# Two-layer graph kernel: adjacency, x and first weights laid out by the host, two scalings exchanged between engines, one block for both layers, the first layer unrolled

## The chip, the cores and the metric

The kernel runs on one core of one Trainium2 chip. The metric is the device time of one execution in microseconds; lower is better. Three executions of the kernel before took 1162.37 to 1163.65 us, median 1163.1. A separate profiled execution took 1164.62 us, of which the span from the first to the last instruction is 1162.8.

## The reference

Sixteen independent graphs of 512 nodes with 128 features, and an integer adjacency matrix for each, pass through two layers.

```python
def L0(x, adj):                       # graph attention twice, then feed-forward
    def gat(h, W, a):
        Wh = h @ W
        e = leaky_relu(Wh @ a[:F] + swap(Wh @ a[F:]), 0.2)
        att = softmax(where(adj > 0, e, -9e15), axis=1)    # over the rows
        return att @ Wh
    h = layernorm(x + gat(gat(x, W1, a1), W2, a2), g1, b1)
    return layernorm(h + relu(h @ w_ff1 + b_ff1) @ w_ff2 + b_ff2, g2, b2)

def L1(x, adj):                       # 8 heads of 16, one value matrix per relation
    q, k = heads(x @ Wq + bq), heads(x @ Wk + bk)
    attn = softmax(q @ k.T / 4)
    out = sum(attn * (adj == r) @ heads(x @ Wv[r] + bv[r]) for r in range(4))
    x = layernorm(x + merge(out) @ Wo + bo)
    return layernorm(x + gelu(x @ W1 + b1) @ W2 + b2)
```

The adjacency of the data drawn here holds only 0 and 1. The kernel has a shorter path for the second layer for this case and a general one for other codes.

## The kernel before, in words

Each engine's stream of instructions is written out by hand; the order in the program is the order on the engine, and semaphores join the streams. There are two blocks, one after the other: `graph_layer` computes L0 for all sixteen graphs (called batches) and leaves its results in SBUF (`xs`); `attention` computes L1. Between them all engines finish the first block.

`Preparation` (L50) loads the weights. The first layer's W1, W2 and their vectors come in six DMAs on ScalarE's queue (L86 to L91), TensorE turns both matrices, ScalarE copies them, and two small products give `wcat` = [W1 W2 | W1 W2 a2 | W1 a1 ...], with which one product per chunk of x (`x_weights`, L546) gives a batch's values and both score vectors. `vector_late` (L167) is a chain on VectorE that splits the value biases of the second layer into three bf16 parts; it comes before VectorE's first step. Wq and Wk are loaded as they are and reordered by ScalarE in step 3 (`scalar_late`).

The first layer is a pipeline over batches. `steps` (L456) runs sixteen steps: four written out, ten in a loop of five passes of two, two written out; a `tail` drains the pipeline. In step t four batches are at work:

- batch t begins: SyncE loads x (twice: `x_in` to be turned, `xs` as the residual) and the adjacency as int32, 1 MB. GpSimd's `encode` (L469, run one step ahead) clamps the adjacency to -1..4 in four instructions, one per chunk of 128 rows, reading with a stride of four words and writing bf16 `code`; TensorE turns it in sixteen 128x128 pieces into PSUM (`turn_codes`), ScalarE casts it from there to int8 `codes` (L712). TensorE turns x (`turn_x`), ScalarE copies it to `x_t` (L723). VectorE's `edges` (L1016) makes the mask `no_edge` from `codes`, `see` (L935) collects which codes occur.
- batch t-1 does its first attention: `spread_row` puts one score vector along the free axis, ScalarE's `lower` (L822) multiplies it by 0.2, VectorE's `leak` and `mask` (L865, L870) build the scores, ScalarE's `exps` the exponentials with their sums, VectorE's `invert` their reciprocals, GpSimd's `scale_x` (L1060) scales the values of the batch to `xw_n`, TensorE's `round_one` multiplies, ScalarE's `keep_hw` (L809) copies the result to `hw`.
- batch t-2 does its second attention in the same way (`scale_hw`, `round_two`), then `add_x`, `norm_stats(0)`, ScalarE's `rstds(0)` (the root, as an exponential of a logarithm) and VectorE's `norm_finish` (L920): four instructions that subtract the mean and multiply by the root, one per 128 columns.
- batch t-3 goes through the feed-forward part and the second norm, whose scaling ScalarE does (`centre`, L828, with a shift that VectorE's `norm_shift` computes), and ends in `keep_x` (L816).

The orders that matter below are VectorE's and ScalarE's within a step:

```python
# VectorE (L950)
scores(1, t-2); scores(0, t-1) with invert(1, t-2) and add_h(t-3) inside
norm_stats(1, t-3); invert(0, t-1); edges(t); norm_shift(t-3)
add_x(t-2); norm_stats(0, t-2); norm_finish(t-2); see(t)
# ScalarE (L701)
lower(1, t-2); lower(0, t-1); keep_h(t-3); cast of codes(t)
hidden and exps(1, t-2); copy of x_t(t); exps(0, t-1); copies of s1 and xw (t)
rstds(1, t-3); centre(t-3); rstds(0, t-2); keep_hw(t-1); keep_x(t-3); copy of s2 (t)
```

In the tail, the first queries and keys of the second layer are computed beside the last batches, and the first 24 peaks (row maxima of its scores, `peak` L304, `most` L314) on TensorE and VectorE. A flag (`general`) says whether other codes than 0 and 1 occur; at the head of the second block each engine waits for it, reads it into a register and branches (`both_paths`, L1202).

Of the kernel before, what the change touches and what calls it, by code (L numbers as in the profile page):

```python
# [6 lines left out]
BF16 = mybir.dt.bfloat16  # L7
# [6 lines left out]
P = 128  # L14
# [35 lines left out]
class Preparation:  # L50
# [3 lines left out]
    def __init__(self, nc, z, w, io, keep, sb, banks, lent):  # L54
        def sem(name):
            return keep.enter_context(nc.semaphore("prep_" + name))

        D, R = z.D, z.R
        self.nc, self.z, self.w, self.banks = nc, z, w, banks
        self.raw1, self.raw2 = sb("raw1", [P, D]), sb("raw2", [P, D])  # L60
        self.raw1_t, self.raw2_t = sb("raw1_t", [P, D]), sb("raw2_t", [P, D])
        self.a1_in, self.a2_in, self.a2 = sb("a1_in", [P, 2]), sb("a2_in", [P, 2]), sb("a2", [P, 2])
        self.right = sb("right", [P, D + 4])
# [6 lines left out]
        self.turned, self.copied, self.mult, self.wcat_ready = sem("turned"), sem("copied"), sem("mult"), sem("wcat_ready")  # L70
# [5 lines left out]
        raw1, raw2, a1_in, a2_in, rows = self.raw1, self.raw2, self.a1_in, self.a2_in, self.rows  # L76
# [3 lines left out]
        def by_place(v):  # L80
            return v.rearrange("(h d) -> d h", h=HEADS)

        self.wqk = [sb(f"wqk{n}", [P, D]) for n in range(2)]
        self.reordered = sem("reordered")

        self.loads = [  # L86
            (raw1[:, :], io["L0_gnn_W1"]), (raw2[:, :], io["L0_gnn_W2"]),

            (a2_in[:, 0:1], io["L0_gnn_a2"][D:2 * D, :]), (a2_in[:, 1:2], io["L0_gnn_a2"][0:D, :]),
            (a1_in[:, 0:1], io["L0_gnn_a1"][D:2 * D, :]), (a1_in[:, 1:2], io["L0_gnn_a1"][0:D, :]),  # L90
        ]  # L91
# [7 lines left out]
            (self.wqk[0][:, :], io["L1_gnn_Wq"]), (self.wqk[1][:, :], io["L1_gnn_Wk"]), (w["wo"][:, :], io["L1_gnn_Wo"]),  # L99
# [26 lines left out]
    def scalar(self, act):  # L126
        D, banks = self.z.D, self.banks
        for dst, src in self.loads:
            act.dma_start(dst, src).then_inc(self.loaded, 16)
        self.nc.scalar.preload_act_table_set("natural_log_exp_and_others")  # L130

        act.wait_ge(self.loaded, 16 * len(self.loads))
# [3 lines left out]
        act.wait_ge(self.turned, 1)  # L136
        act.copy(self.raw1_t[:, :], banks[0][:, 0:D]).then_inc(self.copied, 1)
        act.copy(self.raw2_t[:, :], banks[1][:, 0:D]).then_inc(self.copied, 1)
        act.copy(self.right[:, 0:D], self.raw2[:, :]).then_inc(self.copied, 1)
# [6 lines left out]
    def scalar_late(self, act):  # L146

        for n, name in enumerate(("wq", "wk")):
            act.copy(self.w[name][:, :].rearrange("p (d h) -> p h d", h=HEADS),
                     self.wqk[n][:, :].rearrange("p (h d) -> p h d", h=HEADS)).then_inc(self.reordered, 1)  # L150

    def tensor(self, pe):
        D, banks, ident = self.z.D, self.banks, self.w["ident"]
        pe.wait_ge(self.ident_made, 4)
        pe.wait_ge(self.loaded, 16 * len(self.loads))
        pe.transpose(banks[0][:, 0:D], self.raw1[:, :], ident[:, :])
        pe.transpose(banks[1][:, 0:D], self.raw2[:, :], ident[:, :]).then_inc(self.turned, 1)
        pe.wait_ge(self.copied, 3)
        pe.wait_ge(self.vectors_scaled, 4)
        pe.matmul(banks[2][:, 0:2], self.raw2_t[:, :], self.a2[:, :], start=True, stop=True).then_inc(self.mult, 1)  # L160
        pe.wait_ge(self.copied, 4)
        pe.matmul(banks[3][:, 0:D + 4], self.raw1_t[:, :], self.right[:, :], start=True, stop=True).then_inc(self.mult, 1)
# [202 lines left out]
def graph_layer(nc, z, w, io, xs, codes, other, general, flagged, shared, first_qk, sem_b, keep):  # L365
# [5 lines left out]
    with ExitStack() as ctx:  # L371
# [1638 lines left out]
```

## Time and profile before

| what | value |
|---|---|
| median of three runs | 1163.1 us |
| profiled execution, own time | 1164.62 us |
| its span | 1162.8 us |
| TensorE, matmuls | 1064.1 us busy (92%) |
| VectorE | 945.6 us busy (81%) |
| ScalarE | 733.2 us busy (63%) |
| GpSimd | 625.3 us busy (54%) |
| mean granted TensorE clock, share of full | 0.973 |

The first layer takes the first 402 us or so of the span, the second the rest. A row of the profile in order of time gives the start in us from the span's start, the duration, the engine, the line of the kernel, the operation and its tiles, the number of instructions merged into it, and in brackets the idle time before it with what ended that. Durations of neighbouring instructions can overlap a little, since an instruction's end is counted to its last write.

### The profile page before, as it was taken

What the parts mean: (1) busy time and instruction counts of PE and PEld (TensorE: products, weight loads), DVE (VectorE), ACT (ScalarE), POOL (GpSimd) and SP (SyncE); (2) the same over time, 40 slices, a digit from 0 to 9 for tenths busy, and PEclk for the clock granted to TensorE, in tenths of its full rate; (3) what the DMA queues carried; (4) which work ended last, traced back from release to release, by engine and by line L of the source; (5) the groups of instructions that cost most, each with busy time, mean ns of one, the idle gap of its engine ahead of it and who ended that gap; (6) DMA issues with size and microseconds to landing.
All of it is one profiled execution on the core that took longest, in us unless ns stands there. A gap on an engine that the chain in (4) does not pass through costs nothing. (4 is left out here: it accounts for less than half of the span.)

```text
span 1162.8 us, 21550 instructions
## 1 busy us (share of the span) xinstructions
PE 1064.1 (92%) x6087; PEld 515.9 (44%) x6087; DVE 945.6 (81%) x2278; ACT 733.2 (63%) x1339; POOL 625.3 (54%) x522
## 2 busy tenths in 40 slices
PE   3599999999989599999999999999999999999995
PEld 2576766767756223333333333333333333244442
DVE  5589999999996678888888888889888888748777
ACT  2568778787785465656665666566656665654442
POOL 3342432423312078888878887888788887700000
PEclk8699999999999889999999999999999999999998
DMA  4413112131104033314330433043304320000000
GB/s 147 132 55 109 56 62 100 54 108 54 55 33 141 18 104 106 100 34 120 104 99 32 118 104 99 32 118 104 99 32 118 104 78 1 1 10 28 36 36 36
DMA packets 49552, 86.62 MB, mean 74 GB/s; under 512 B 8919, under 2 KB 35927, under 8 KB 44378
## 3 DMA queue, kind: packets, MB, share of 16 engines
q1 hardware_dynamic: 46586, 85.59, 24.0%
q10 hardware_dynamic: 2912, 0.40, 0.2%
q8 instruction: 23, 0.38, 0.1%
q14 instruction: 31, 0.25, 0.1%
HBM read 52.12 MB, written 29.36 MB: 70 GB/s over the span
## 5 line engine op out<-in xcount | busy, mean ns | idle before, releaser
L1581 DVE TENSOR_REDUCE top<-b_peak 128x1 f32<-128x512 f32 x488 | 320.3, 685 | 75.2 <-PE b_peak L1264 73.4
L1426 ACT ACTIVATE b_prob<-b_score 128x1024 f32<-128x1024 f32 x256 | 257.9, 1026 | 156.8 <-PE b_score L1279 111.5
L1769 POOL TENSOR_TENSOR b_picked<-b_prob,mask 128x512 f32<-128x512 f32 x192 | 233.9, 1239 | 61.9 <-ACT b_prob L1426 48.7
L1769 POOL TENSOR_TENSOR b_picked<-b_prob,b_mask 128x512 f32<-128x512 f32 x185 | 226.3, 1244 | 55.6 <-ACT b_prob L1426 45.0
L1058 POOL TENSOR_TENSOR a_hw_n<-a_hw,a_inv 128x512 f32<-128x512 f32 x16 | 16.7, 1042 | 173.2 <-DVE a_inv L902 90.1
L1264 PE MATMUL b_peak<-b_k_stack,b_q_stack 96*128 96x512 bf16 x256 | 98.4, 384 | 6.8 <-DVE top L1581 6.4
L1264 PE MATMUL b_peak<-shared 96*128 96x512 bf16 x232 | 90.4, 391 | 10.4 <-issue 6.5
L845 ACT ACTIVATE a_att<-a_att,a_least 128x512 f32<-128x512 f32 x128 | 91.4, 717 | 9.1 <-DVE a_least L874 9.1
L874 DVE CUSTOM_DVE_ANT_0 a_att<-a_att,a_no_edge 128x512 f32<-128x512 f32 x128 | 86.8, 696 | 0.0
L475 POOL TENSOR_SCALAR a_code<-a_adj_in 128x512 bf16<-128x512 int32 x64 | 73.1, 1143 | 18.4 <-DMA a_adj_in<-in_adj 13.4
L1279 PE MATMUL b_score<-shared 98*128 98x512 bf16 x256 | 77.8, 385 | 0.0
L1279 PE MATMUL b_score<-b_q_stack,b_k_stack 98*128 98x512 bf16 x256 | 76.2, 379 | 0.0
L605 PE MATMUL a_pair<-a_xw_n,a_att 128*128 128x130 f32 x512 | 63.9, 285 | 11.2 <-POOL a_xw_n L1064 11.2
L1264 PEld LDWEIGHTS b_peak<-b_k_stack,b_q_stack 96*128 96x128 bf16 x256 | 24.6, 96 | 102.1 <-DVE top L1581 61.8
L1306 PE MATMUL b_o_ps<-b_picked,b_dval 128*32 128x512 f32 x512 | 68.2, 604 | 1.6 <-DVE b_picked L1595 1.6
L1886 ACT ACTIVATE shared<-b_score,bff 128x512 f32<-128x512 f32 x48 | 33.0, 687 | 56.9 <-PE b_score L1848 56.8
L579 PE MATMUL a_mid<-a_h_t,wff 128*128 128x512 f32 x128 | 62.6, 609 | 6.7 <-ACT a_hid L839 5.6
L1306 PE MATMUL b_o_ps<-b_prob,b_val 128*32 128x512 f32 x512 | 67.1, 595 | 1.5 <-ACT b_o_t L1437 0.5
L1306 PE MATMUL b_o_ps<-b_picked,dval 128*32 128x512 f32 x512 | 68.2, 605 | 0.0
L1306 PE MATMUL b_o_ps<-b_prob,val 128*32 128x512 f32 x512 | 67.0, 595 | 1.0 <-ACT b_o_t L1437 0.3
L605 PEld LDWEIGHTS a_pair<-a_xw_n,a_att 128*128 128x128 f32 x512 | 61.5, 198 | 13.6 <-issue 13.6
L595 PE MATMUL a_turn<-a_hw_n,a_att 128*128 128x128 f32 x512 | 63.7, 286 | 4.1 <-POOL a_hw_n L1058 4.1
(240 smaller groups left out, 2019.9 us busy)
## 6 DMA issues: line engine op xcount, KB each, us to landing
a_adj_in<-in_adj SPq DMA_DIRECT2D x16, 1024.0 KB, 5.0
scratch<-shared SPq DMA_DIRECT2D x32, 384.0 KB, 2.6
shared<-scratch SPq DMA_DIRECT2D x16, 768.0 KB, 6.9
scratch<-shared SPq DMA_DIRECT2D x32, 256.0 KB, 2.1
b_q_stack<-scratch SPq DMA_DIRECT2D x8, 768.0 KB, 5.5
b_k_stack<-scratch SPq DMA_DIRECT2D x8, 768.0 KB, 8.3
a_x_in<-in_x SPq DMA_DIRECT2D x16, 256.0 KB, 2.7
xs<-in_x SPq DMA_DIRECT2D x16, 256.0 KB, 5.2
```

The costliest lines, as they stand in the source:

```text
L475: eng.tensor_scalar(code[:, c, :].rearrange("p (k q) -> p k q", k=C), adj_in[:, c, :].rearrange("p (q k) -> p k q", k=C), CODE_HI, CODE_LO ...
L579: pe.matmul(mid[f % 2][:, :], w["wff1"][0][:, f * P:(f + 1) * P], h_t[:, :], start=True, stop=True).then_inc(mid_done, 1)
L595: mm = pe.matmul(turn[:, ic * D:(ic + 1) * D], att[1][:, jc, ic * P:(ic + 1) * P], hw_n[:, jc, :], start=(jc == 0), stop=(jc == C - 1))
L605: mm = pe.matmul(pair[:, ic // 2, at:at + D + 2], att[0][:, jc, ic * P:(ic + 1) * P], xw_n[:, jc, :], start=(jc == 0), stop=(jc == C - 1))
L845: act.activation(att[k][:, c, :], att[k][:, c, :], ACT.Exp, bias=least[k][:, c:c + 1], scale=-1.0, accum_out=total[k][:, c:c + 1]).then_in ...
L874: dve.tensor_tensor_reduce(att[k][:, c, :], att[k][:, c, :], no_edge[par][:, c, :], 1.0, HIGHEST, ALU.add, ALU.min, least[k][:, c:c + 1]). ...
L1264: pe.matmul(peak[hh % 2][:, :], q_stack[par][0:K, h, c * P:(c + 1) * P], k_stack[par][0:K, h, :], start=True, stop=True).then_inc(sem("pea ...
L1279: mm = pe.matmul(score[u][:, k, :], k_stack[par][:, h, c * P:(c + 1) * P], q_stack[par][:, h, :], start=True, stop=True)
L1306: mm = pe.matmul(o_ps[32 * hh:32 * hh + 32, :], v[:, c, GH * g + hh, :], src[:, hh, :], start=(c == 0 and rel is None), stop=(c == C - 1 a ...
L1426: act.activation(prob[s % 2][:, 2 * u:2 * u + 2, :], score[u][:, :, :], ACT.Exp, scale=float(DH) ** -0.5).then_inc(sem("exp_ready"), 1)
L1581: dve.tensor_reduce(top[g][:, hh, c:c + 1], peak[hh % 2][:, :], AX.X, ALU.max, negate=True).then_inc(sem("peak_read"), 1)
L1769: pool.tensor_tensor(picked[(NR * s + rel) % 2][:, hh, :], prob[s % 2][:, hh, :], m, ALU.mult).then_inc(sem("picked_pool"), 1)
```

## The change

The host lays out four things before the launch: the adjacency turned, in the order in which it lies in SBUF; x turned, as a second input beside x; W1 and W2 turned, W2 and the vectors in one array `first`; Wq and Wk with their columns reordered. In the kernel the turns and copies that did this fall away: `turn_codes`, the cast of `codes`, `turn_x`, the copy to `x_t`, the turns and copies of the first weights, `scalar_late`. `encode` now reads four contiguous rows and writes int8 `codes` directly, and waits, from step 1 on, until `scaled[0]`, that is until VectorE's new `scale_rows` has run. The first adjacency is loaded in four pieces.

Three tasks change engines: the scaling of the first attention's values goes from GpSimd (`scale_x`, one instruction) to VectorE (`scale_rows`, four); the copy to `hw` goes from ScalarE to VectorE (`keep_hw`, now last in VectorE's step); the scaling of the first norm goes from VectorE (`norm_finish`) to ScalarE (`finish`, four), with a shift that VectorE computes (`first_shift`). `norm_stats` is split into statistics and means (`norm_mean`), with the inversion between them.

All sixteen steps are written out. Both layers stand in one block, so engines pass from one to the other alone; each reads the flag within the tail, and the branch uses the register. In the tail the last four peaks come before the last batch's turn, and the flag is computed earlier.

```diff
         def steps(eng, step):
-            for t in range(4):
+            for t in range(B):
                 if t == 3:
                     eng.wait_ge(prep.late_loaded, 16 * len(prep.late_loads))
-                step(t, t % 2, True, t >= 1, t >= 2, t >= 3, True)
-            with eng.Fori(2, B // 2 - 1) as half:
...
+                step(t, t % 2, True, t >= 1, t >= 2, t >= 3, t < B - 1)
         def encode(eng, b, chunks):
...
-                eng.tensor_scalar(code[:, c, :].rearrange("p (k q) -> p k q", k=C),
-                                  adj_in[:, c, :].rearrange("p (q k) -> p k q", k=C),
-                                  CODE_HI, CODE_LO, ALU.min, ALU.max).then_inc(code_ready, 1)
+                eng.tensor_scalar(codes[:, b, c, :], adj_in[:, c, :], CODE_HI, CODE_LO, ALU.min, ALU.max).then_inc(code_ready, 1)
...
             def step(t, par, begin, first, second, feed, more):      # TensorE
                 if second:
                     spread_row(1, t - 2)
+                if begin:
+                    x_weights(t)
                 if feed:
                     turn_h(t - 3)
-                if begin:
-                    turn_codes(t)
-                    turn_x(t)
...
             def step(t, par, begin, first, second, feed, more):      # ScalarE
...
-                if begin:
-                    act.wait_ge(code_turned, t + 1)
-                    act.copy(codes[:, t, :, :], code_ps[:, :, :]).then_inc(codes_kept, 1)
...
                 if second:
                     rstds(0, t - 2)
-                if first:
-                    keep_hw(t - 1)
+                    finish(t - 2)
                 if feed:
                     keep_x(t - 3)
...
+            def finish(b):
+                act.wait_ge(shift0_ready, b + 1)
+                for c in range(C):
+                    last = act.activation(y[0][:, c, :], y[0][:, c, :], ACT.Identity, bias=shift0[:, c:c + 1],
+                                          scale=rstd[0][:, c:c + 1])
+                last.then_inc(norm_ready, 1)
...
+            def first_shift(b):                                      # VectorE
+                dve.wait_ge(norm_ready, b)
                 dve.wait_ge(rstd_ready[0], b + 1)
+                dve.scalar_tensor_tensor(out=shift0[:, :], in0=mv[0][:, :, 0], scalar=-1.0, in1=rstd[0][:, :],
+                                         op0=ALU.mult, op1=ALU.mult).then_inc(shift0_ready, 1)
+            def scale_rows(b):
+                dve.wait_ge(hw_done, b)
+                dve.wait_ge(inv_ready[0], b + 1)
                 for c in range(C):
+                    last = dve.tensor_scalar(xw_n[:, c, :], xw[:, b, c, 0:D + 2], inv[0][:, c:c + 1], None, ALU.mult)
+                last.then_inc(scaled[0], 1)
...
                 if first:
                     invert(0, t - 1)
+                    scale_rows(t - 1)
+                if feed:
+                    norm_mean(1, t - 3)
                 if begin:
                     edges(t, par)
...
                     norm_stats(0, t - 2)
-                    norm_finish(t - 2)
+                    norm_mean(0, t - 2)
                 if begin:
                     see(t)
+                if second:
+                    first_shift(t - 2)
+                if first:
+                    keep_hw(t - 1)
...
                 if second:                                           # GpSimd
                     scale_hw(t - 2)
-                if first:
-                    scale_x(t - 1)
                 if more:
+                    if first:
+                        pool.wait_ge(scaled[0], t)
                     encode(pool, t + 1, range(C))
```

## Rows read from the trace of the kernel before

**Rows 1.** The page, second part: busy tenths and TensorE's granted clock, 40 slices.
```profile
PE   3599999999989599999999999999999999999995
DVE  5589999999996678888888888889888888748777
PEclk8699999999999889999999999999999999999998
```

**Rows 2.** Timeline of VectorE, 120 to 170 us: one step. Start, duration, engine, line, operation.
```profile
128.93 1.41 DVE L867 SCALAR_TENSOR_TENSOR a_att<-a_row,a_hw,a_low 128x512 f32<-128x512 f32 x2
...
140.01 0.89 DVE L911 BATCH_NORM_STATS2 a_stats<-a_mid 128x6 f32<-128x128 f32 x4
...
141.35 0.14 DVE L902 RECIPROCAL a_inv<-a_total 128x4 f32<-128x4 f32 x1
141.46 1.23 DVE L1020 TENSOR_SCALAR a_no_edge<-codes 128x2048 bf16 x1
142.61 1.01 DVE L932 SCALAR_TENSOR_TENSOR a_shift<-a_mv,a_rstd 128x4 f32<-128x4 f32 x1
143.54 0.68 DVE L1033 TENSOR_TENSOR a_y<-a_turn,xs 128x512 f32<-128x512 f32 x1
...
146.43 2.63 DVE L925 TENSOR_SCALAR a_y<-a_y,a_mv,a_rstd 128x128 f32<-128x128 f32 x4 [0.78 <-ACT a_rstd L858]
148.97 0.68 DVE L940 TENSOR_TENSOR a_seen<-a_seen,codes 128x512 int32<-128x512 int32 x1
149.86 1.41 DVE L867 SCALAR_TENSOR_TENSOR a_att<-a_row,a_hw,a_low 128x512 f32<-128x512 f32 x2 [0.21 <-ACT a_low L826]
```

**Rows 3.** Timeline of ScalarE, 120 to 170 us: the same step.
```profile
140.85 0.19 ACT L845 ACTIVATION_READ_ACCUMULATOR a_att<-a_att,a_least 128x1 f32 x1
...
143.72 1.51 ACT L833 ACTIVATE a_y<-a_mid,a_shift,a_rstd 128x128 f32<-128x128 f32 x4 [1.64 <-DVE a_shift L932]
...
147.66 0.59 ACT L813 COPY a_hw<-a_pair 128x520 f32<-128x520 f32 x1 [1.38 <-PE a_pair L605]
148.19 0.78 ACT L819 ACTIVATE xs<-a_mid,columns 128x512 f32 x1
...
149.11 1.09 ACT L826 ACTIVATE a_low<-a_row 128x512 f32<-128x512 f32 x2
```

**Rows 4.** Timelines of GpSimd: the same step, and the tail (325 to 425 us).
```profile
141.75 1.85 POOL L1064 TENSOR_TENSOR a_xw_n<-shared,a_inv 128x520 f32<-128x520 f32 x1 [3.10 <-issue]
143.69 4.76 POOL L475 TENSOR_SCALAR a_code<-a_adj_in 128x512 bf16<-128x512 int32 x4
...
351.17 1.05 POOL L1064 TENSOR_TENSOR a_xw_n<-shared,a_inv 128x520 f32<-128x520 f32 x1 [3.37 <-issue]
```

**Rows 5.** Timeline of VectorE in the tail, 325 to 425 us, where GpSimd encodes nothing.
```profile
334.05 1.12 DVE L925 TENSOR_SCALAR a_y<-a_y,a_mv,a_rstd 128x128 f32<-128x128 f32 x4 [0.78 <-ACT a_rstd L858]
...
356.13 0.16 DVE L932 SCALAR_TENSOR_TENSOR a_shift<-a_mv,a_rstd 128x4 f32<-128x4 f32 x1 [0.76 <-ACT a_rstd L858]
```

**Rows 6.** Timeline of all engines, 0 to 45 us: GpSimd's first instructions.
```profile
0.24 0.10 POOL L2000 MEMSET const-float32-0.0<- 128x1 f32 x1 [0.24 <-issue]
...
1.55 0.29 POOL L122 CAST ident_b<-ident 128x128 bf16<-128x128 f32 x1
...
1.92 0.53 POOL L124 MEMSET bias<- 128x512 bf16 x1
```

**Rows 7.** Timeline of all engines, 0 to 45 us: the first batch's first attention.
```profile
33.29 0.18 DVE L902 RECIPROCAL a_inv<-a_total 128x4 f32<-128x4 f32 x1 [6.70 <-ACT a_att L845]
...
35.63 6.82 PE L605 MATMUL a_pair<-a_xw_n,a_att 128*128 128x130 f32 x32 [3.09 <-POOL a_xw_n L1064]
...
44.67 0.75 DVE L867 SCALAR_TENSOR_TENSOR a_att<-a_row,a_hw,a_low 128x512 f32<-128x512 f32 x1 [8.63 <-ACT a_low L826]
```

**Rows 8.** Timeline of VectorE, 325 to 425 us: the seam between the two layers.
```profile
399.22 0.69 DVE L317 TENSOR_REDUCE top<-a_turn 128x1 f32<-128x512 f32 x1 [2.87 <-PE a_turn L311]
...
407.69 0.69 DVE L1581 TENSOR_REDUCE top<-b_peak 128x1 f32<-128x512 f32 x1 [5.98 <-PE b_peak L1264]
```

More of the change, by code:

```diff
@@ L144, in scalar @@
         act.wait_ge(self.consts_made, 1)
[L146 to L150, printed above, removed]
     def tensor(self, pe):
-        D, banks, ident = self.z.D, self.banks, self.w["ident"]
-        pe.wait_ge(self.ident_made, 4)
[L155 to L162, printed above, removed]
+        D, banks = self.z.D, self.banks
+        pe.wait_ge(self.vectors_scaled, 4)
+        pe.matmul(banks[2][:, 0:2], self.w2_t, self.a2[:, :], start=True, stop=True).then_inc(self.mult, 1)
+        pe.wait_ge(self.copied, 1)
+        pe.matmul(banks[3][:, 0:D + 4], self.w1_t, self.right, start=True, stop=True).then_inc(self.mult, 1)
+        pe.wait_ge(self.ident_made, 4)
     def vector(self, dve):
@@ L504, in _ @@
             ident, ident_b = w["ident"], w["ident_b"]
-            def turn_x(b):
-                pe.wait_ge(x_loaded, 16 * b + 16)
-                if not (isinstance(b, int) and b < 3):
-                    pe.wait_ge(summed[0], b - 2)
-                for c in range(C):
-                    mm = pe.transpose(turn[:, c * P:(c + 1) * P], x_in[:, c, :], ident[:, :])
-                mm.then_inc(x_turned, 1)
             def turn_h(b):
@@ L709, in step @@
                     keep_h(t - 3)
-                if begin:
-                    act.wait_ge(code_turned, t + 1)
-                    act.copy(codes[:, t, :, :], code_ps[:, :, :]).then_inc(codes_kept, 1)
-                if feed:
-                    hidden(t - 3, 0)
-                for f in range(C):
-                    if feed and f + 1 < FC:
-                        hidden(t - 3, f + 1)
-                    if second:
-                        exps(1, t - 2, ((0,), (1, 2), (3,), ())[f])
-                if begin:
-                    act.wait_ge(xw_done, t)
-                    act.wait_ge(x_turned, t + 1)
-                    act.copy(x_t[:, :], turn[:, :]).then_inc(x_t_ready, 1)
-                if first:
-                    exps(0, t - 1, range(C))
                 if begin:
@@ L733, in step @@
                 if feed:
+                    hidden(t - 3, 0)
+                for f in range(C):
+                    if feed and f + 1 < FC:
+                        hidden(t - 3, f + 1)
+                    if second:
+                        exps(1, t - 2, ((0,), (1, 2), (3,), ())[f])
+                if first:
+                    exps(0, t - 1, range(C))
+                if feed:
                     rstds(1, t - 3)
@@ L807, in keep_h @@
                                scale=w["col"]["L0_gnn_g_ln1"]).then_inc(h_t_ready, 1)
-            def keep_hw(b):
-                if not (isinstance(b, int) and b == 0):
-                    act.wait_ge(scaled[1], b)
-                act.wait_ge(hw_done, b + 1)
-                act.copy(hw[:, :, :].rearrange("p (a c) d -> p a (c d)", a=2),
-                         pair[:, :, 0:2 * (D + 2)]).then_inc(hw_ready, 1)
+            def finish(b):
+                act.wait_ge(shift0_ready, b + 1)
+                for c in range(C):
+                    last = act.activation(y[0][:, c, :], y[0][:, c, :], ACT.Identity, bias=shift0[:, c:c + 1],
+                                          scale=rstd[0][:, c:c + 1])
+                last.then_inc(norm_ready, 1)
             def keep_x(b):
@@ L988, in tail @@
                 norm_stats(0, B - 2)
-                norm_finish(B - 2)
+                norm_mean(0, B - 2)
+                first_shift(B - 2)
+                keep_hw(B - 1)
                 first_qk.remainder(dve, row[0][:, :], 1, 0)
```

209 lines of the change are left out of this document (111 added, 98 removed).

## The prediction

> **What bounds the kernel now.** I read the page's forty slices first [rows 1]: TensorE and VectorE are both near full from the third slice on, so busy shares can't say which of them sets the pace of the first layer; the first two slices also run at a lowered TensorE clock. So I took one step of the layer (one batch) in order of time, engine by engine. VectorE's step runs from its first score at 128.93 to the next first score at 149.86: a period of 20.93 us [rows 2]. Between these stand almost no gaps. But the step is not VectorE's own: follow the chain that ends in 149.86. The scores and masks of the older and the newer batch last to 140.01; ScalarE's last exponential is read out at 140.85 + 0.19 [rows 3]; VectorE inverts the sums at 141.35; GpSimd scales the rows from 141.75 for 1.85; TensorE's round then ends in the copy of `hw` at 147.66; that copy, two short ones and `lower` at 149.11 lead to the score at 149.86 [rows 2 to 4]. Both chains, VectorE's instructions and this circle over four engines, need the same 20.9 us; shortening one alone gives nothing.
>
> A third thing is in these rows. The one-step subtraction `norm_shift`, 128x4, takes 1.01 at 142.61 [rows 2], and 0.16 where GpSimd is idle [rows 5]. It ends when GpSimd's scaling ends (143.60) and before GpSimd's next start. The four scalings of the norm take 2.63 under GpSimd's encoding [rows 2, 4] and 1.12 without it [rows 5]. In the other direction, GpSimd's scaling needs 1.85 beside VectorE's `edges` and 1.05 alone [rows 4]. So certain VectorE instructions and GpSimd's exclude each other, one whole instruction at a time, and take turns. The sum from PSUM (143.54, 0.68) ran beside GpSimd's encoding unharmed [rows 2, 4].
>
> **The change, step by step (steps 3 to 14, twelve of them).** Times are from the step's first score, in us.
>
> Up to the inversion nothing of VectorE's changes: the masks end at 11.08, the last exponential is out at 12.1, the inversion (now ahead of the means, whose 0.3 it used to stand behind) comes at 12.2. Then `scale_rows`: four 128x130 scalings. The nearest row is the norm's four at 128x128, 1.12 alone; with 0.15 for the inversion they end at 13.5. TensorE can begin its round then instead of at GpSimd's end, 143.60 or 14.7: 1.2 us gained on that circle. TensorE also loses the turns of adjacency and x, ScalarE the cast and the copy behind them: all of it time that VectorE's step covers, so nothing is booked for them in these steps.
>
> Now VectorE's own tail. GpSimd's encoding waits for `scaled[0]`, so it starts 0.25 after 13.5 (141.75 followed the inversion's end by 0.26). `edges` is issued there too, behind the four means (0.3): a tie at 13.75. What does one of the four encodings cost? Before, 1.16 each with its gaps, reading with a stride of four words [rows 4]; now it reads in order and writes bytes. No row shows that. A fill of 512 columns that reads nothing took 0.53 and the old row is the upper end, 1.16. The nearest row is the cast, which reads in order: 128 columns in 0.29, of which 0.10 is the smallest memset's time, so 4 x 0.19 + 0.10 = 0.86 for 512 [rows 6]. I take 0.86.
>
> With `edges` first it runs 13.75 to 14.9. GpSimd's first encoding, held till then, runs to 15.76 and holds `norm_shift` to 15.95; the second runs beside the sum, the statistics and the means, which need 2.1 from issue to end (143.54 to 146.43 less the 0.78 wait) and end at 18.05; the third ends at 17.7, the fourth at 18.6, and `see`, which reads two SBUF tensors, waits for it and ends at 19.25. `first_shift` follows, to 19.4 (the root is ready 0.78 after the means, 18.83). If the encoding wins the tie, the same count ends at 19.8.
>
> Then comes the wait that the change adds. The four norm scalings moved to ScalarE wait for `first_shift`, and ScalarE works in order: behind them stand `keep_x`, the copy of s2 and, in the next step, `lower`, on which VectorE's first score waits. Four scalings cost 1.51 in the nearest row (`centre`, from PSUM; from SBUF 1.3 to 1.8 bounds it), `keep_x` to `lower` 0.92, `lower` to the score 0.75 [rows 2, 3]; with 0.1 to start, 3.3. `keep_hw` on VectorE (0.6 as ScalarE had it) and the turn of that row (0.7) lie beside this. VectorE, which used to do the norm in that stretch, has nothing: about 2.4 us idle per step. Next score: 19.4 + 3.3 = 22.7, less about 0.2 that overlapping starts give back: 22.5. The step is 1.6 longer, 12 x 1.6 = +19.
>
> The ends: an encoding at 0.53 gives `first_shift` at 18.7 and a step longer by 0.8 (+10); at 1.16 it ends at 20.5 and the step is longer by 2.7 (+32). If GpSimd held nothing, the chain is 13.75 + 1.15 + 0.13 + 2.1, root 0.78, shift 0.15, then 3.3: 21.35, still 0.4 longer (+5). TensorE loses work in these steps and is no bound in any of them.
>
> On the encoding the Trainium skill (GPSIMD Engine Reference, Performance pitfalls for Q7 kernels) says that int32 reads more than two elements apart cost about half as much again per element. By that the encoding falls from 1.13 to an estimated 0.75, the step is 1.2 longer and the sum some 5 us lower; no row here shows it.
>
> **The start.** VectorE sat idle for 6.70 before the first inversion at 33.29, waiting for exponentials [rows 7]; these stood on ScalarE behind the cast and the copy of the second batch. With those gone the exponentials follow the masks, which ended at 33.29 - 6.70 = 26.59; the inversion comes about 1.05 later (as in the steady step, 140.01 to 141.04): 5.65 gained, and 0.95 more since 2.34 from inversion to TensorE becomes 1.4. In all -6.6, carried through steps 1 and 2, where TensorE's rounds at a lowered clock (6.82; the clock line of [rows 1] has a 6 there) stay. Earlier weights and adjacency in four pieces give nothing further: the first scores stand behind VectorE's chain on the value biases, itself behind a load issued after the adjacency, and the second encoding may now fall into that chain. Ends 0 and -9.
>
> **The last batches and the seam.** Twice in the tail the norm lies open: 0.15 + 0.1 + 1.51 for 1.12, and once `keep_hw` and the later `lower` too: +2. The last four peaks no longer stand behind TensorE's wait for the last norm: -2.9 [rows 8]. Reading the flag on VectorE between them costs something that no row shows alone: between 0 and the whole 5.98 of the seam; I take 1, since the seam holds a read, a jump and the code's arrival. Of those 5.98, the block's end and the read go: -2 (ends 0 and -5). Together -2. Step 15 has no encoding: +0.4. For the loop nothing is booked: no gap of VectorE in the step stands at its turn.
>
> **Sum:** -6.6 + 19 + 0.4 - 2 = +11 on the profiled execution's 1164.6, so 1175.6; the shown runs' median stands 1.5 below that execution, so 1174.
>
> **Rivals.**
> 1. Forecast, 1174: chance 0.45.
> 2. The encoding stays at its old price: +32 in place of +19: 1187. For it: two operations and a conversion per element stay. Against it: the cast's row. 0.17.
> 3. The other side, faster: GpSimd doesn't hold VectorE in these steps, because shorter encodings fall into the sum and the statistics, which it doesn't disturb. Then +5: -6.6 + 5 + 0.4 - 2 = -3, so 1160. It decides when each encoding is below about 0.5 or the exclusion spares `edges`. For it: the sum at 143.54; against it: the 1.01 of `norm_shift`. A larger seam or start would add up to 5. 0.20.
> 4. The start doesn't gain: the second encoding, now early, holds VectorE's bias chain and the first masks by what ScalarE gives back: +18, 1181. Against it: VectorE waited 6.70 there. 0.18.
>
> **The numbers.** A measurement here can't tell less than 0.2%, about 2.3 us. The third case centres just below that border, so most of it and a little of the first give faster 0.20; the border itself 0.11; slower 0.69. The range 1158 to 1188 holds the third and second cases' centres and leaves out a tenth on each side; the likeliest case's own is 1166 to 1182.
>
> **What would show it.** Right: VectorE idle about 2.4 before the first score of a step, released by `lower`; four ScalarE scalings right behind `first_shift`; `norm_shift` still near 1 us; the period near 22.5; the first inversion near 27. Wrong: a period at or below 20.9, an encoding near 1.13 or 0.5, or no wait before the first score.

## The result: 0.3% faster where a loss was forecast, and the profile after

The changed kernel takes 1159.68 us (median of 7; 1159.17 to 1160.75) against 1163.1 for the kernel before in the same set: ratio 0.9973, 95% interval 0.9963 to 0.9982. A second set gave 1159.59 against 1162.37, ratio 0.9979, 0.9968 to 0.9989. Forecast was 1174; the true sign had a chance of 0.20. The profiled execution took 1159.68, with a span of 1157.9, 4.9 below the span before.

The page after, second part, answers to [rows 1]: busy tenths and granted clock in 40 slices.

```profile
PE   2688888888887799999999999999999999999995
DVE  5688788888886678887888888888888888748777
PEclk9899999999999799999999999999999999999998
```

The first two slices have a granted clock of 9 and 8 where before had 8 and 6, and VectorE is less full in the first layer (8 and 7 where 9 stood): it stands idle for longer, and it spends less time in held instructions, which count as busy. An instruction is called held here when its duration is longer than in rows where GpSimd is idle, because an instruction of GpSimd has to end first. How much each stage gave or took is read at four points: the first score of step 3 and of step 15, the first score of the tail, and TensorE's first peak of the second layer.

| stretch | before | after | difference | forecast |
|---|---|---|---|---|
| start to the first score of step 3 | 66.27 | 56.68 | -9.6 | -6.6 |
| steps 3 to 14 | 250.48 | 254.89 | +4.4 | +19 |
| step 15 | 20.73 | 20.76 | 0.0 | +0.4 |
| tail and seam | 69.56 | 67.88 | -1.7 | -2 |
| second layer to the end of the span | 755.76 | 757.69 | +1.9 | 0 |
| sum | 1162.8 | 1157.9 | -4.9 | +11 |

Of the error of 16, the steps make 14.6. They are read first. Timeline of VectorE after, one step from its first score at 120.93, answers to [rows 2].

```profile
133.24 0.88 DVE L892 TENSOR_SCALAR a_xw_n<-shared,a_inv 128x130 f32<-128x130 f32 x4
134.32 1.19 DVE L1009 TENSOR_SCALAR a_no_edge<-codes 128x2048 bf16<-128x2048 int8 x1
135.43 0.57 DVE L905 SCALAR_TENSOR_TENSOR a_shift<-a_mv,a_rstd 128x4 f32<-128x4 f32 x1
135.92 0.68 DVE L1022 TENSOR_TENSOR a_y<-a_turn,xs 128x512 f32<-128x512 f32 x1
...
138.05 0.66 DVE L913 TENSOR_TENSOR a_seen<-a_seen,codes 128x512 int32<-128x512 int32 x1
138.87 0.16 DVE L885 SCALAR_TENSOR_TENSOR a_shift<-a_mv,a_rstd 128x4 f32<-128x4 f32 x1 [0.16 <-ACT a_rstd L816]
138.97 0.70 DVE L899 COPY a_hw<-a_pair 128x520 f32<-128x520 f32 x1
142.10 1.41 DVE L825 SCALAR_TENSOR_TENSOR a_att<-a_row,a_hw,a_low 128x512 f32<-128x512 f32 x2 [2.43 <-ACT a_low L784]
```

Timelines of ScalarE and GpSimd after, the same step, answer to [rows 3, 4].

```profile
139.07 1.65 ACT L770 ACTIVATE a_y<-a_y,a_shift,a_rstd 128x128 f32<-128x128 f32 x4 [0.31 <-DVE a_shift L885]
140.62 0.76 ACT L777 ACTIVATE xs<-a_mid,columns 128x512 f32<-128x512 f32 x1
...
141.37 1.07 ACT L784 ACTIVATE a_low<-a_row 128x512 f32<-128x512 f32 x2
```

```profile
134.34 3.73 POOL L452 TENSOR_SCALAR codes<-a_adj_in 128x512 int8<-128x512 int32 x4 [3.74 <-DVE a_xw_n L892]
```

The idle 2.43 ahead of the score, released by `lower`, and the four scalings right behind `first_shift` are as forecast; from the end of `first_shift` (139.03) to the score is 3.1. What differs is where that end lies: 18.1 after the step's first score, not 19.4. `norm_shift` still waits (0.57), but `see` runs in 0.66, as it does undisturbed, and the period is 21.17, not 22.5.

The encoding's price alone is in the group of its line after.

```profile
L452 POOL TENSOR_SCALAR codes<-a_adj_in x64: 614/614/2404, 5.3 to 306.9; 128x512 int8<-128x512 int32 x64
```

The three figures are shortest, median and longest. The median is 0.614; the first of each step is a held one (1.65 in the step above, the longest 2.40).

The start after, timelines of VectorE and TensorE, answers to [rows 7].

```profile
24.44 0.68 DVE L832 CUSTOM_DVE_ANT_0 a_att<-a_att,a_no_edge 128x512 f32<-128x512 f32 x1
...
26.17 0.18 DVE L860 RECIPROCAL a_inv<-a_total 128x4 f32<-128x4 f32 x1 [1.05 <-ACT a_att L803]
26.46 0.88 DVE L892 TENSOR_SCALAR a_xw_n<-shared,a_inv 128x130 f32<-128x130 f32 x4
```

```profile
27.49 5.72 PE L575 MATMUL a_pair<-a_xw_n,a_att 128*128 128x130 f32 x32 [12.38 <-DVE a_xw_n L892]
```

The masks of the first batch end at 25.1 (26.59 before), the inversion follows 1.05 behind the last of them as forecast, and TensorE starts 1.32 after the inversion (2.34 before).

The seam after, timeline of VectorE, answers to [rows 8].

```profile
395.50 0.68 DVE L296 TENSOR_REDUCE top<-a_turn 128x1 f32<-128x512 f32 x1
400.85 0.69 DVE L1577 TENSOR_REDUCE top<-b_peak 128x1 f32<-128x512 f32 x1 [4.67 <-PE b_peak L1256]
```

### The profile page after: what moved, and what is told of

Read it like the earlier page. It is cut to its first block and busy times, and to the rows that moved or that the text cites. A ratio compares the mean times of both kernels' runs of the same rounds, so it can differ in the third digit from the quotient of the medians.

```text
span 1157.9 us, 20509 instructions
## 1 busy us (share of the span) xinstructions
PE 1037.3 (90%) x5765; PEld 486.5 (42%) x5765; DVE 927.8 (80%) x2310; ACT 712.7 (62%) x1350; POOL 579.8 (50%) x506
## 5 line engine op out<-in xcount | busy, mean ns | idle before, releaser
L452 POOL TENSOR_SCALAR codes<-a_adj_in 128x512 int8<-128x512 int32 x64 | 56.5, 883 | 69.7 <-DVE a_xw_n L892 55.1
L825 DVE SCALAR_TENSOR_TENSOR a_att<-a_row,a_hw,a_low 128x512 f32<-128x512 f32 x64 | 46.4, 746 | 34.7 <-ACT a_low L784 34.7
L575 PE MATMUL a_pair<-a_xw_n,a_att 128*128 128x130 f32 x512 | 62.0, 280 | 13.2 <-DVE a_xw_n L892 13.2
```

The lines of the kernel that those rows point to most:

```text
L452: eng.tensor_scalar(codes[:, b, c, :], adj_in[:, c, :], CODE_HI, CODE_LO, ALU.min, ALU.max).then_inc(code_ready, 1)
L575: mm = pe.matmul(pair[:, ic // 2, at:at + D + 2], att[0][:, jc, ic * P:(ic + 1) * P], xw_n[:, jc, :], start=(jc == 0), stop=(jc == C - 1))
```

## The experiments

Each is the changed kernel with one edit, unless its text says otherwise; the diffs show the lines within a step, and the tail has the same edit where it has the same lines. "Step" is the time from the first score of a step to the next in the steady stretch, read in the trace of each run.

### slow_encode: the encoding's old price

```diff
-  eng.tensor_scalar(codes[:, b, c, :], adj_in[:, c, :], ...
+  eng.tensor_scalar(codes[:, b, c, :].rearrange("p (k q) -> p k q", k=C),
+                    adj_in[:, c, :].rearrange("p (q k) -> p k q", k=C), ...
...
```

The host's order of the adjacency is changed to match, so the codes are the same.

> The changed kernel with one thing taken back: the host lays each chunk of the adjacency so that GpSimd's encoding reads with a stride of four words again; all else as after. Theory A (the turn-taking with VectorE is as the prediction had it, only the price of an encoding was mis-sized): one encoding undisturbed goes from 0.61 back to about 1.13 us; the first one, held beside edges, ends about 0.5 later, norm_shift is held by as much, first_shift comes 0.6 to 1.7 later, the step goes from 21.2 to 21.8 to 22.9 and the time from 1160 to 1167 to 1180. Theory B (nothing of the step hangs on the encoding; the step is set elsewhere): the same longer encodings, but a step of 21.2 and 1160 within 2.

Measured: 1176.82, ratio 1.0109 (1.0092 to 1.0126), step 22.54. First the group of the encoding's line, then VectorE's and GpSimd's timelines in a step that began at 127.08.

```profile
L452 POOL TENSOR_SCALAR codes<-a_adj_in x64: 1078/1133/2897, 5.2 to 325.4; 128x512 int8<-128x512 int32 x64
```

```profile
141.59 1.06 DVE L905 SCALAR_TENSOR_TENSOR a_shift<-a_mv,a_rstd 128x4 f32<-128x4 f32 x1
...
144.70 0.90 DVE L913 TENSOR_TENSOR a_seen<-a_seen,codes 128x512 int32<-128x512 int32 x1
145.52 1.03 DVE L885 SCALAR_TENSOR_TENSOR a_shift<-a_mv,a_rstd 128x4 f32<-128x4 f32 x1
...
149.62 1.41 DVE L825 SCALAR_TENSOR_TENSOR a_att<-a_row,a_hw,a_low 128x512 f32<-128x512 f32 x2 [2.46 <-ACT a_low L784]
```

```profile
140.49 6.04 POOL L452 TENSOR_SCALAR codes<-a_adj_in 128x512 int8<-128x512 int32 x4 [3.74 <-DVE a_xw_n L892]
```

With the median at 1.13, `norm_shift` waits for the first encoding (1.06), `see` for the third (0.90 for 0.66), and the small `first_shift`, 128x4, for the fourth (1.03 for 0.16). It ends 19.5 after the score; 3.1 later comes the next. Theory A holds and B falls: the encoding's duration decides the step, and with its old price the change would have been a loss of 1.1%. The taking of turns is also plain: `see` slipped in between the third and the fourth. And the read order is what sets the price, not the type written: in the kernel before, which reads with the same stride and writes bf16, the median is 1.118.

### gate_shift: the encodings moved behind norm_shift

```diff
-  if first: pool.wait_ge(scaled[0], t)
+  if t >= 3: pool.wait_ge(shift_ready, t - 2)
+  elif first: pool.wait_ge(scaled[0], t)
   encode(pool, t + 1, range(C))
```

> The changed kernel with GpSimd's encodings held until norm_shift has run instead of until scale_rows has. Theory A (taking turns, one instruction at a time): norm_shift falls from 0.57 to 0.16; the four encodings end about 0.9 later; see waits for the third and first_shift for the fourth, so first_shift ends where it does now and the step stays at 21.2 within 0.2. Theory B (only the large edges is in the way of an encoding, and see and first_shift aren't held): the step is shorter by the 0.4 of norm_shift, 20.8, the time 1155.

Measured: 1156.67 in one execution, step 20.97. Timelines of VectorE and GpSimd.

```profile
135.73 0.15 DVE L905 SCALAR_TENSOR_TENSOR a_shift<-a_mv,a_rstd 128x4 f32<-128x4 f32 x1
...
137.93 0.71 DVE L913 TENSOR_TENSOR a_seen<-a_seen,codes 128x512 int32<-128x512 int32 x1
138.76 0.37 DVE L885 SCALAR_TENSOR_TENSOR a_shift<-a_mv,a_rstd 128x4 f32<-128x4 f32 x1
```

```profile
136.10 3.01 POOL L452 TENSOR_SCALAR codes<-a_adj_in 128x512 int8<-128x512 int32 x4 [5.21 <-DVE a_shift L905]
```

Between the two theories. `norm_shift` gives back its 0.4; `see` came just as the third encoding ended and lost only 0.05, where theory A had it wait longer; `first_shift` waited 0.2 for the fourth, which ends at 139.11. So half of the 0.4 stays. Both instructions stand in turn with the encodings, as A says; the tie went better than it said.

### lower_first: the norm's scaling behind lower

```diff
 lower(0, t - 1)
 if feed:
+    finish(t - 3)
     keep_h(t - 3)
...
 rstds(0, t - 2)
-finish(t - 2)
```

> The changed kernel with ScalarE's four norm scalings (finish) put behind the next step's two lower instructions, directly ahead of keep_h that needs their turned result. Theory A (the step's end is the wait that the change added: first_shift, finish 1.65, keep_x 0.76, lower): lower is then held only by keep_hw and the turn of its row, near 140.45 on the old count, the first score comes 1.0 earlier, the step is 20.2 and the time 1160 - 13 = 1147. Theory B (another circle is as long: norm, turn, feed-forward, sum): the idle stretch ahead of the first score shrinks, but the same time comes back as a wait of VectorE for the feed-forward sum or of ScalarE for the masks; step 21.2, time 1160 within 2.

Measured: 1200.75, ratio 1.0308 (1.029 to 1.0326), step 23.9. Neither theory has it: the first wait shrinks as A said, and in the middle of the step comes another that is longer than B allowed. Timelines of VectorE, ScalarE and TensorE, and the stretch of the feed-forward part by busy times (the column behind GpSimd's is the granted clock).

```profile
155.66 1.41 DVE L826 SCALAR_TENSOR_TENSOR a_att<-a_row,a_hw,a_low 128x512 f32<-128x512 f32 x2 [1.60 <-ACT a_low L785]
...
167.51 0.18 DVE L861 RECIPROCAL a_inv<-a_total 128x4 f32<-128x4 f32 x1 [3.46 <-ACT a_att L804]
```

```profile
155.90 1.64 ACT L771 ACTIVATE a_y<-a_y,a_shift,a_rstd 128x128 f32<-128x128 f32 x4
158.43 0.78 ACT L764 ACTIVATE a_h_t<-a_out,columns 128x512 f32<-128x512 f32 x1 [0.89 <-PE a_out L496]
```

```profile
159.26 5.40 PE L548 MATMUL a_mid<-a_h_t,wff 128*128 128x512 f32 x8 [0.95 <-ACT a_h_t L764]
```

```profile
157.70:165.00 7.30, 6.35 (x14) 2.73 (x15) 6.35 (x15) 4.26 (x9) 0.00 (x0) 0.77 0.56 202
```

The scaling is the head of a second circle: its turn on TensorE, `keep_h`, the feed-forward products, `hidden`, and behind `hidden` on ScalarE the exponentials of the second attention, for whose inversion VectorE waits 3.46. TensorE, idle 1.95 and 0.95 around the turn, then runs its eight products in 5.40 at a granted clock of 0.77 of full over this stretch; in the changed kernel the same eight took 3.95 at 1.00. That is 1.45 of the 2.7 by which the step is longer. So `finish` is on two paths at once, to `lower` and to the feed-forward part, and neither of the two places tried serves both.

### norm_vector: the norm's scaling back on VectorE, behind keep_hw

```diff
-  if second: first_shift(t - 2)      # and finish(t - 2) on ScalarE
   if first: keep_hw(t - 1)
+  if second: norm_finish(t - 2)
```

> The changed kernel with the first norm's scaling back on VectorE (norm_finish, four instructions, behind keep_hw); first_shift falls away. Theory A (the scaling on ScalarE is what stands ahead of lower): VectorE's 2.4 idle are filled with 1.1 to 1.3 of scalings, lower follows the turn of keep_hw's row, the first score comes about 1.0 earlier; step 20.2, time 1147. Theory B (another circle binds): step 21.2, time 1160 within 2. If the encoding held the scalings as before the change (2.63), the gain would be gone as well, but with scalings of over 0.5 each.

Measured: 1141.19, ratio 0.9812 (0.9796 to 0.9829), step 20.10. It beats both kernels. Timeline of VectorE.

```profile
134.45 0.70 DVE L904 COPY a_hw<-a_pair 128x520 f32<-128x520 f32 x1
135.06 1.11 DVE L883 TENSOR_SCALAR a_y<-a_y,a_mv,a_rstd 128x128 f32<-128x128 f32 x4
136.74 1.41 DVE L822 SCALAR_TENSOR_TENSOR a_att<-a_row,a_hw,a_low 128x512 f32<-128x512 f32 x2 [0.57 <-ACT a_low L781]
```

Theory A by the trace: the four scalings take 1.11, unheld, in the time that VectorE spent waiting, and 0.57 of idle remains. Against the changed kernel, steps 3 to 15 gain 14.1, and the stretch from the tail's first score to the first peak of the second layer, which theory A left out, shrinks by 3.8, from 67.88 to 64.05. Together 18, as the medians have it (18.5). That is what moving this one task cost the change.

### layout_only: all three exchanged tasks back

The edit: `scale_rows` is replaced by GpSimd's `scale_x`, VectorE's `keep_hw` by ScalarE's, `finish` and `first_shift` by `norm_finish` ahead of `see`; the means stand behind their statistics again, and the encoding has no wait of its own.

> The changed kernel with the three exchanged tasks back where they were (values scaled on GpSimd, hw copied by ScalarE, norm scaled on VectorE in its old place, means directly behind their statistics); the host's layout, the one block and the written-out steps stay. Theory A (the layout and the start bring the gain, the exchanges cost some tenths of a us a step): the circle over GpSimd's scaling keeps the step at 20.8 to 20.9, the start keeps 6 to 9 of its gain, the seam its 1 to 3: 1153 to 1157, some 3 to 7 below after. Theory B (the exchanges are what lets the start and the steps gain): slower than after by 3 to 10.

Measured: 1151.69, ratio 0.989 (0.9874 to 0.9907), step 20.75; the first score of step 3 at 58.48, 7.8 before that of the kernel before. Theory A, 1.3 below its range. The step is set by GpSimd's scaling, as in the kernel before: timelines of GpSimd and TensorE.

```profile
133.49 1.85 POOL L1055 TENSOR_TENSOR a_xw_n<-shared,a_inv 128x520 f32<-128x520 f32 x1 [2.96 <-issue]
```

```profile
135.49 3.82 PE L575 MATMUL a_pair<-a_xw_n,a_att 128*128 128x130 f32 x32 [0.54 <-POOL a_xw_n L1055]
```

So the layout, the one block and the written-out steps bring 1.1% without the exchanges, and the exchanges together cost about 8 us of that by the medians. At the first score of step 3 the changed kernel is 1.8 ahead of this trace (56.68), but five traces whose instructions are the same up to there lie between 56.09 and 57.93, so most of the 1.8 can be scatter.

### nv_scale_pool, nv_keep_act, nv_gate: what bounds norm_vector

These three change `norm_vector`. The first puts the scaling of the values back on GpSimd, the second the copy to `hw` back on ScalarE behind `rstds(0)`, the third adds the edit of gate_shift.

> norm_vector with the scaling of the first attention's values back on GpSimd (one instruction) in place of VectorE's four. Theory A (this exchange brings something: GpSimd's scaling falls beside edges and TensorE's first round waits for it): a scaling of 1.5 to 1.9 beside edges, the round starts 0.5 to 1 later, step 20.5 to 21, start of step 2 about 1 later. Theory B (the round waits for the second round anyway): step 20.1 within 0.1.

Measured: 1142.94 in one execution, step 20.10; the first score of step 2 at 36.55 (35.21). Timelines of GpSimd and VectorE.

```profile
130.38 1.05 POOL L1057 TENSOR_TENSOR a_xw_n<-shared,a_inv 128x520 f32<-128x520 f32 x1 [2.70 <-issue]
```

```profile
130.04 0.18 DVE L857 RECIPROCAL a_inv<-a_total 128x4 f32<-128x4 f32 x1 [0.24 <-ACT a_att L800]
130.28 0.38 DVE L877 BATCH_NORM_AGGREGATE a_mv<-a_stats 128x2 f32<-128x6 f32 x4
130.58 1.94 DVE L1012 TENSOR_SCALAR a_no_edge<-codes 128x2048 bf16<-128x2048 int8 x1
```

Theory B for the step; the start is 1.3 later, which is within that point's scatter (35.01 to 36.55 in the eight traces whose instructions are the same up to there). GpSimd takes its turn first here (1.05, undisturbed) and `edges` is the one held (1.94): the means stand between the inversion and `edges` now, while in layout_only `edges` followed at once and GpSimd was held (1.85). By these two traces it is the 0.3 of means moved between that brought something, not the change of engine; no run moves the means alone.

> norm_vector with the copy to hw back on ScalarE, behind rstds(0). Theory A (this exchange changes nothing once the norm is on VectorE: the copy ends as early on either engine, and keep_x and the short copy behind it still end before the turned row is read): step 20.1 within 0.15. Theory B: the copy pushes keep_x and lower back by its 0.6, step 20.7.

Measured: 1140.95 in one execution, step 19.98. Theory A.

> norm_vector (norm scaled on VectorE behind keep_hw; measured 1141.2, step 20.10) with GpSimd's encodings held until norm_shift has run, so that norm_shift costs 0.16 in place of 0.56. Theory A (what is late next is TensorE's circle: feed-forward sum, turn, second round, first round, keep_hw, turn, lower): VectorE reaches keep_hw 0.4 earlier, but TensorE's round ends no earlier; the step stays at 20.1 within 0.1, 1141 within 2. Theory B (VectorE's own chain still sets the step): 19.7, and 1136.

Measured: 1141.9, ratio 0.9827 (0.9811 to 0.9844), step 20.11. Timeline of VectorE.

```profile
131.01 0.15 DVE L910 SCALAR_TENSOR_TENSOR a_shift<-a_mv,a_rstd 128x4 f32<-128x4 f32 x1
...
134.30 0.70 DVE L904 COPY a_hw<-a_pair 128x520 f32<-128x520 f32 x1 [0.37 <-PE a_pair L575]
```

Theory A: `norm_shift` is down to 0.15, and the 0.4 comes back as a wait of `keep_hw` for TensorE's first round, which itself follows the second round without a gap. By this trace TensorE's circle is the next bound.

### two_blocks, loop, whole_first: the terms outside the steps

The first gives each layer its own block again, with the flag read at the head of the second; the second has `with eng.Fori(2, B // 2 - 1) as half:` around steps 4 to 13 on all engines but GpSimd; the third loads the first adjacency in one transfer, behind x.

> The changed kernel with the two layers in two blocks again: every engine finishes the first block, and waits for the flag, reads it and branches at the head of the second. All else, the early computation of the flag and the order of the last peaks too, as after. Theory A (the term of the sum for the seam, 2 gained, 1 paid for the read between the peaks): the gap on VectorE from the last peak of the first layer to the first of the second grows from 4.67 to about 6; time 1161 to 1162. Theory B (the seam is the arrival of the second layer's code and the first products, whatever the block): gap within 0.3 of 4.67, time 1160 within 1.

Measured: 1162.8, ratio 0.9996 (0.9987 to 1.0005). Timeline of VectorE.

```profile
403.66 0.69 DVE L1575 TENSOR_REDUCE top<-b_peak 128x1 f32<-128x512 f32 x1 [7.17 <-PE b_peak L1254]
```

A gap of 7.17 against 4.67 (4.13 to 4.85 in the other traces of kernels with one block): theory A with a larger size. The one block, with the flag read ahead of the seam, is worth 2.5 by this pair, and without it the medians leave nothing of this change's gain.

> The changed kernel with steps 4 to 13 in a loop of five passes of two again on all engines but GpSimd, whose steps stay written out. Theory A (what the prediction booked): nothing; the turn of the loop falls into the idle stretches of each engine, 1160 within 1. Theory B: the turn stands on the circle through ScalarE and TensorE at the head of a step, 0.2 to 0.4 in every second step: 1161 to 1162, with periods that alternate.

Measured: 1162.87, ratio 0.9997 (0.9986 to 1.0008), steps of 21.25 to 21.30, which differ from one to the next by 0.05 at most. From the first score of step 4 to that of step 14 it takes 212.76 (212.18 written out), so the loop's ten steps cost 0.6: most are 0.1 longer than the 21.17 to 21.19 written out, where one of the ten takes 21.54. The first score of step 2 comes 0.9 later as well (36.42), but that point scatters by as much between traces with the same start, so that part isn't the loop's for certain. The 3.2 us between the medians are more than the trace shows. Part of the rest goes with TensorE's granted clock: of the loop's twelve executions and of two_blocks' eleven, those with a mean of 0.982 or less have a median span 2 us longer than those at 0.983 or more, and the changed kernel's fifteen all lie at 0.983 to 0.986. Why the clock is lower in some stays open.

> The changed kernel with the first adjacency in one transfer behind x instead of four pieces around it. Theory A (what the prediction said of the pieces: nothing further): the first score of step 2 stays within 0.5 of 35.54 and the time within 1 of 1160. Theory B (the pieces let the first encoding and with it the first steps start early and bring part of the 9.1 gained at the start): step 2 starts 1 to 3 later.

Measured: 1157.8 in one execution; step 2 begins at 34.40. Theory B falls: the pieces bring nothing, as the prediction said. Step 2 even begins 1.1 earlier than with the pieces, where theory A allowed 0.5, and ahead of all traces with them (35.01 at the least); in one execution, so a loss by the pieces is suggested and not shown.

> The changed kernel itself once more, as measure for the runs beside it and for two_blocks and loop. If the 3 us that those two lost against 1159.7 are theirs, this gives 1158.5 to 1161; if they are the scatter between sets of runs, 1162 to 1163.

Measured: 1159.59 (1158.14 to 1161.49), ratio 0.9979. So the 3 us of two_blocks and loop are hardly scatter between sets of runs.

## Why the prediction was wrong, point by point

**The step that failed: an encoding's price, 0.86, and what was made of it.** The prediction bounded it by 0.53 and 1.16 and took the middle from the cast's row; it measures 0.61. The cast's price per column was carried over to an instruction that reads and writes without a stride as well, and it was too high by 0.25. Four such pieces and the issue of `edges` decide whom GpSimd meets. In the trace, counted from the step's first score as the prediction counts, `scale_rows` (0.88, where 1.12 was taken from the norm) ends at 13.2, `edges` at 14.6, `norm_shift` with the first encoding at 15.1, the means at 17.2. The other three encodings are through at 17.1, so `see` isn't held, and `first_shift` ends at 18.1, not 19.4; with 3.1 for ScalarE that is 21.2, not 22.5. Two estimates start from these ends. At 1.13, with `see` between the third encoding and the fourth and `first_shift` behind it, the count gives 19.6 and 22.7; slow_encode measured 22.54. At 0.86 the fourth encoding would run to 18.0, `see` would wait for it, and the step would be 21.9. So of the error of 1.3 the encoding's price makes 0.7 and `scale_rows` 0.3; the last 0.3 is that `norm_shift` ended 0.5 after `edges`, less than the recorded 0.61 of the encoding between them, where the count had 0.86 and 0.19 one after the other. The order of the waits was right, the durations in it were too long, and at the measured ones the wait of `see` falls away; the forecast's 22.5 is what the step takes at the old price. The prediction's lower end (0.53, a step longer by 0.8) was still 0.4 too long, 0.3 of it from `scale_rows`.

**The step's other parts held, one by half.** VectorE is idle for 2.43 ahead of the score (about 2.4 said), and 3.1 lie between `first_shift` and the score (3.3 less 0.2 said). `norm_shift` is still held, but takes 0.57, where near 1 was said. That the wait for `finish` is what the step ends on is shown by norm_vector.

**The rivals.** The third, 1160, has the right time and only half the reason: it wanted encodings below 0.5 or an exclusion that spares `edges`. Neither is so: `edges` holds the first encoding and `norm_shift` waits. What came true is its first clause, shorter encodings that fall into the sum and the statistics. That its +5 for the steps is so near to the measured +4.4 is in part luck: the 0.4 that `norm_shift` waits, which it had left out, is made up by the 0.3 of `scale_rows`; in its sum, the start's error of 3.0 is offset in part by the second layer's 1.9, and the medians moved 1.5 less than the spans. The second rival's case, the old price, is what slow_encode sets up: 1176.8, 10 less than its 1187. The fourth is half there: the early second encoding does hold the end of the bias chain (0.98 for 0.74 and 0.72 for 0.41), but it no longer holds the masks, as the start shows.

**The start: -9.6, where -6.6 was said.** The first inversion comes at 26.17 (near 27 said). Two parts were missed. Before, the four masks of the first batch took 0.84, 0.91, 0.90 and 1.55, because GpSimd's second encoding ran from 20.45 to 26.0 beside them; now that encoding begins at 15.90, inside VectorE's bias chain, and the masks take 0.68: 1.5 gained. The prediction saw that the encoding would move there and feared a loss; it did not ask whom it had been holding. Timelines of GpSimd and VectorE of the kernel before, and of GpSimd after:

```profile
20.45 5.58 POOL L475 TENSOR_SCALAR a_code<-a_adj_in 128x512 bf16<-128x512 int32 x4 [8.47 <-DMA a_adj_in<-in_adj]
```

```profile
25.02 1.55 DVE L874 CUSTOM_DVE_ANT_0 a_att<-a_att,a_no_edge 128x512 f32<-128x512 f32 x1
```

```profile
15.90 5.31 POOL L452 TENSOR_SCALAR codes<-a_adj_in 128x512 int8<-128x512 int32 x4 [7.09 <-DMA a_adj_in<-in_adj]
```

Another 1.1 is TensorE's first round, 5.72 for 6.82, which the prediction left as it was. The granted clock is 1.00 (2.4 GHz) from 27 to 34 us after the change, and 0.51 (near the lower level, 1.2 GHz) from 35 to 42 before it. But the clock isn't shown to be the cause: TensorE runs 16 matmuls in the 3 us from 28 on after the change and 25 in the 5 us from 36 on before it, some 5 a microsecond both times, and only at 32 us has it reached 11; and in the eight traces with this start the round takes 5.47 to 6.61 (3.75 in the steady steps). What keeps it slow at first stays open, and much of the 1.1 can be scatter. Step 2 gives the last 0.5. By layout_only 7.8 of the 9.6 come without the exchanges, and most of the rest can be scatter.

**Tail and seam: -1.7 for -2, by other terms.** The gap at the seam went from 5.98 to 4.67, so 1.3 was gained there and not 2, although in the changed kernel the one block is worth 2.5; the 2.87 ahead of the last four peaks is gone as booked; the read of the flag between VectorE's peaks, priced at 1, leaves no gap in its row of peaks; the norm costs 3.8 by norm_vector, where 2 was said. One collision was not foreseen: with `scale_x` gone from GpSimd's tail, its `third_part` moves up beside two masks, which take 1.66 and 1.64 for 0.68 (the terms overlap, and their sum isn't the stretch).

```profile
342.66 1.66 DVE L832 CUSTOM_DVE_ANT_0 a_att<-a_att,a_no_edge 128x512 f32<-128x512 f32 x1
...
344.25 1.64 DVE L832 CUSTOM_DVE_ANT_0 a_att<-a_att,a_no_edge 128x512 f32<-128x512 f32 x1
```

**The loop**, booked at nothing, is worth 0.6 by its trace and 3.2 by its median, in part with a lower clock. **The second layer** lost 1.9 where nothing was booked. TensorE and VectorE issue the same work there. In the trace after, a wait of 0.82 at 534.89 follows a DMA issue of ScalarE that took 1.70 (0.61 in its place before).

```profile
530.41 1.70 ACTq L1476 DMA_DIRECT2D b_q_stack<-b_top_lo  x1
```

```profile
534.89 0.66 PE L1334 MATMUL b_misc<-ident,shared 128*128 128x128 f32 x4 [0.82 <-DVE shared L1629]
```

Over all traces of this case the layer takes 755.8 to 758.5, in slow_encode 756.0; before's is the lowest. So this is taken for scatter between executions, argued and not shown.

**How the sum stands to the medians.** The spans differ by 4.9, the medians by 3.4, because the profiled execution before lay 1.5 above its median, as the prediction said.

On the encoding, the GPSIMD Engine Reference of the Trainium skill (Performance pitfalls for Q7 kernels) says that int32 reads more than two elements apart cost about half as much again. The direction agrees; slow_encode against the changed kernel measures 1.133 for 0.614, 85% more, and the estimate of 0.75 that the prediction made from the rule was nearer to the truth than the 0.86 that it used. On the turns, SBUF — State Buffer of the Trainium skill (SBUF: two separate sides) calls the ports that GpSimd shares with some of VectorE's instructions (those in a two-port mode or with two inputs from SBUF) an exclusive lock, held for a whole instruction by whichever starts first. nv_scale_pool and layout_only agree: where GpSimd's scaling starts 0.20 ahead, `edges` is held and takes 1.94, and where `edges` starts 0.26 ahead, the scaling takes 1.85.

## What to carry to other kernels

Before moving a task to an idle engine, follow everything that waits for its result: here four scalings stood at the head of two circles, and 1.65 us on the idle engine cost more than 1.1 on the busy one. When two engines take turns, count with the durations themselves and not with a middle value: a quarter of a microsecond in each of four pieces is by estimate the difference between +0.4 and +1 a step, and with it the sign: slow_encode, at the old price, is 1.1% slower than the kernel before. And ask of every instruction that moves whom it has been holding where it was.

## What the runs showed of the hardware that was not expected

- A GpSimd clamp of 128x512 int32 to int8 takes 0.61 us read in order and 1.13 read with a stride of four words.
- Where instructions of GpSimd and VectorE exclude each other, they alternate: in slow_encode `see`, which came during the third encoding, ran before the fourth, and behind it the 128x4 `first_shift`, 0.16 elsewhere, took 1.03. The sum from PSUM (0.68) and the statistics (0.87) run beside the encodings unheld.
- The end of one block, the start of the next and the reading of the flag there cost 2.5 us more at the seam than passing on inside a block (7.17 against 4.67).
